# A new order of the engines' instruction lists, and the first layer's weights loaded in a transfer of their own

**Profile.** How to read it: one execution, slowest core, us unless ns; L and a number is a source line. 1 busy time by engine, 2 the same in 40 slices (tenths; PEclk the granted TensorE clock), 3 DMA queues, 4 the chain that set the end, 5 groups by cost and what they waited for, 6 DMA issues and landing times.

```text
span 240.3 us, 11015 instructions
## 1 busy us (share of the span) xinstructions
PE 198.8 (83%) x4951; PEld 152.7 (64%) x4951; DVE 128.0 (53%) x227; ACT 117.3 (49%) x306; POOL 34.9 (15%) x61
## 2 busy tenths in 40 slices
PE   2795887999799879998859889788869969997754
PEld 0564665777567659776546768466657857785643
DVE  0689999768687231188801335775252132664540
ACT  0554344344663583662573165154536874474311
POOL 4930300004301303223000110110101100200000
PEclk9999999889999999999985799999999988999965
DMA  6980000000000000000000000000000000000000
GB/s 157 389 296 0 3 5 7 3 4 0 3 3 3 3 3 0 0 3 4 4 0 5 3 4 5 5 3 3 5 3 5 1 5 0 5 3 25 25 25 22
DMA packets 3757, 6.25 MB, mean 26 GB/s; under 512 B 512, under 2 KB 2944, under 8 KB 3456
## 3 DMA queue, kind: packets, MB, share of 16 engines
q1 hardware_dynamic: 3712, 5.57, 6.9%
HBM read 5.04 MB, written 0.52 MB: 23 GB/s over the span
## 4 chain that ended last, share of the span: by engine, by line
PE 62%; DVE 15%; ACT 9%; issue 8%; DMA 2%; POOL 2%; SPq 1%; DVEq 0%; ACTq 0%; POOLq 0%
PE bank L442 31%; PE score L445 17%; PE bank L680 12%; DVE m_col_sb L946 6%; ACT probs_sb L784 3%; PE bank L655 2%; DMA xa_sb<-in_xT 2%; POOL rstd_sb L1067 2%; DVE k_heads_sb L888 1%; ACT att_sb L828 1%; ACT L784 1%; DVE probs_sb L1025 1%; DVE v_ext_sb L919 1%; DVE q_heads_sb L897 1%; DVE v_ext_sb L916 1%
## 5 line engine op out<-in xcount | busy, mean ns | idle before, releaser
L784 ACT ACTIVATE probs_sb<-score 128x1024 f32<-128x1024 f32 (+1 forms) x28 | 26.4, 963 | 33.8 <-PE score L445 33.7
L442 PE MATMUL bank<-v_ext_sb,probs_sb 128*32 128x18 f32 (+1 forms) x2176 | 29.2, 194 | 12.7 <-ACT probs_sb L784 4.9
L442 PEld LDWEIGHTS bank<-v_ext_sb,probs_sb 128*32 128x32 f32 x2176 | 25.0, 116 | 21.4 <-issue 19.4
L946 DVE TENSOR_REDUCE m_col_sb<-score 128x32 f32<-128x2048 f32 (+1 forms) x16 | 30.2, 1888 | 12.2 <-PE score L445 12.0
L442 PE MATMUL bank<-xa_sb,W_sb 128*128 128x256 f32 x64 | 20.4, 440 | 8.6 <-DMA W_sb<-in_mats 4.5
L1065 POOL TENSOR_SCALAR vare_sb<-var_sb 128x2 f32<-128x2 f32 x20 | 4.9, 245 | 154.5 <-ACT att_sb L828 154.5
L897 DVE TENSOR_TENSOR q_heads_sb<-q_kept_sb,small_sb 128x1024 f32<-128x1024 f32 x16 | 19.5, 1219 | 8.8 <-ACT q_kept_sb L793 6.5
L828 ACT ACTIVATE att_sb<-bank 128x128 f32<-128x128 f32 x40 | 10.7, 274 | 24.0 <-PE bank L680 24.0
L1010 DVE TENSOR_TENSOR att_sb<-bank,rstd_sb 128x256 f32<-128x256 f32 x20 | 8.4, 422 | 24.8 <-POOL rstd_sb L1067 24.8
L445 PE MATMUL score<-q_heads_sb,k_kept_sb 32*64 32x256 f32 x512 | 21.1, 403 | 0.4 <-issue 0.3
L888 DVE TENSOR_TENSOR k_heads_sb<-k_kept_sb,small_sb 128x1024 f32<-128x1024 f32 x12 | 14.9, 1243 | 11.1 <-ACT k_kept_sb L803 11.1
(11 more groups left out here) (120 smaller groups left out, 361.9 us busy)
## 6 DMA issues: line engine op xcount, KB each, us to landing
W_sb<-in_mats SPq DMA_DIRECT2D x1, 1152.0 KB, 8.5
W_sb<-in_mats SPq DMA_DIRECT2D x1, 1024.0 KB, 10.6
ctxT_sb<-in_ctxT SPq DMA_DIRECT2D x1, 512.0 KB, 6.2
cn_sb<-in_ctx SPq DMA_DIRECT2D x1, 512.0 KB, 11.9
hid_sb<-in_idx SPq DMA_DIRECT2D x1, 512.0 KB, 6.7
out<-attT_sb SPq DMA_DIRECT2D x4, 128.0 KB, 1.9
xa_sb<-in_xT SPq DMA_DIRECT2D x1, 384.0 KB, 5.0
W_sb<-in_mats SPq DMA_DIRECT2D x1, 320.0 KB, 3.3
```

Source lines behind the costliest of these rows:

```text
L442: return pe.matmul(o, l, r, start=start, stop=stop)
L784: act.activation(dst, src, ACT.Exp, scale=SCALE).then_inc(sem("exp"), 1)
L946: dve.tensor_reduce(o, src, AX.X, ALU.max).then_inc(sem("max"), 1)
```

**Timings so far.**

| what | value |
|---|---|
| time, median of 3 runs | 245.55 us (244.66 to 246.2) |
| the profiled execution: its time, its span | 243.14 us, 240.3 us |
| TensorE (PE) matmul busy | 198.8 us (83% of the span) |
| VectorE (DVE), ScalarE (ACT), GpSimd (POOL) busy | 128.0, 117.3, 34.9 us |
| granted TensorE clock, mean of the span | 0.944 |
| chain of work that ended last, by engine | PE 62%, DVE 15%, ACT 9%, issue 8%, DMA 2%, POOL 2%, SPq 1% |

**Task.**

```python
# x, ctx: (16, 64, 128); heads(): 16 heads of 8 features; attention(...) = softmax(q k^T / sqrt(8)) v
x = ln(x + attention(x Wq, x Wk, x Wv) Wo)                 # "sa": self attention on x
x = ln(x + attention(x Wq, ctx Wk, ctx Wv) Wo)             # "ca": head h sees every 4th key only
x = ln(x + gelu(x W1 + b1) W2 + b2)                        # "f"
kv = ctx Wt
x = ln(x + concat(x, attention(x Wq, kv, kv) Wout) Wupd)   # "l1": key mask
x = ln(x + attention(x Wq, ctx Wk, ctx Wv))                # "l2": causal
x = x + gelu(x W1 + b1) W2 + b2                            # "g"
c = rmsnorm(ctx)                                           # "l3": band mask, relu squared, no softmax
w = where(abs(key_pos - idx) <= 1, relu(rmsnorm(x) Wq (c Wk)^T / sqrt(8)) ** 2, 0)
return x + (w / max(sum(w), 1e-6)) (c Wv) Wo
```

**Modification.** The cost estimates, load times and constants of `timetable()` are other values, and a table `AHEAD` adds an offset to the urgency of 51 kinds of step; times `WORTH` (0.0054) an offset of 100 counts like 0.54 us of start time. The sequence on every engine follows from that. The matrices `sa_k` and `sa_q` come first in the weight array and have a transfer and a semaphore (`w0_loaded`) of their own; the next three (`ident`, `center`, `sa_v`) follow behind the small constants, ahead of the rest of x. The first layer's key and query projections wait for `w0_loaded` only, its value projection for `w1_loaded`. The matmuls before a layer norm (`z`) wait for the prepared weights of number 4, and only the feed-forward's for those of number 1 also, in place of all five. No arithmetic changes.

```diff
-MATS = ["ident", "center", "sa_q", "sa_k", "sa_v",
+MATS = ["sa_k", "sa_q", "ident", "center", "sa_v",
...
-FIRST_MATS, NEXT_MATS = 5, 23
+SA_MATS, FIRST_MATS, NEXT_MATS = 2, 5, 23
...
-    for n, (name, t) in enumerate((("x", 4), ("w1", 4.5), ("cols", 4.5), ("small", 5), ("patterns", 7), ("ctx", 9), ("w2", 12),
-                                   ("w3", 16), ("rest", 19))):
+    for n, (name, t) in enumerate((("x", 3.3), ("w0", 3.7), ("cols", 4.2), ("small", 4.7), ("w1", 5.5), ("x_rest", 7.),
+                                   ("patterns", 7.5), ("ctx", 9.5), ("w2", 13), ("w3", 17), ("rest", 20))):
...
-    add("dve", 1., "gammas", after=[load("w3")])
-    cms = add("act", 4., "ctx_ms", after=[load("rest")])
+    add("dve", .7, "gammas", after=[load("w3")])
+    cms = add("act", 2.4, "ctx_ms", after=[load("rest")])
...
-LEAD = 5.0
+LEAD = 5.3
 TABLE_LOAD = 1.5
-WORTH = 0.01
-SLOW = 0.9
-
-AHEAD = {}
+WORTH = 0.0054
+SLOW = 1.03
+
+AHEAD = {"out": -159, "flip_x f": 18, "v l3": -57, "q_heads sa": -30, "v l2": -45, "band": -186, "exp l3": 84,
+         "ln ca": -54, "av l2": 18, "av l1": -21, "m_row l1": -153, "x_sq l3": -63, "gelu g": 105, "v_even l3": -243,
+         "square l3": -201, "flip_x l1": 393, "k l2": -21, "z l2": -15, "divide l3": -237, "s l1": -21, "exp l1": 165,
...
+         "v_even l1": 6, "k_kept sa": 63, "m_row l2": -21, "q ca": 6, "m l1": -6}
...
             sp.dma_start(x_buf[0][:, tok(0)], a["xT"][:, tok(0)]).then_inc(sem("x_first"), 16)
-            sp.dma_start(W[:, 0:FIRST_MATS, :], a["mats"][:, 0:FIRST_MATS, :]).then_inc(sem("w1_loaded"), 16)
+            sp.dma_start(W[:, 0:SA_MATS, :], a["mats"][:, 0:SA_MATS, :]).then_inc(sem("w0_loaded"), 16)
             sp.dma_start(V[:], a["cols"]).then_inc(sem("v_loaded"), 16)
             sp.dma_start(small[:], a["small"]).then_inc(sem("small_loaded"), 16)
+            sp.dma_start(W[:, SA_MATS:FIRST_MATS, :], a["mats"][:, SA_MATS:FIRST_MATS, :]).then_inc(sem("w1_loaded"), 16)
             sp.dma_start(x_buf[0][:, GT:TOK], a["xT"][:, GT:TOK]).then_inc(sem("x_loaded"), 16)
...
                 if name == "sa":
-                    pe.wait_ge(sem("w1_loaded"), 16)
                     pe.wait_ge(sem("x_loaded" if g else "x_first"), 16)
...
                 o = take("k", name, g)
+                if name == "sa":
+                    pe.wait_ge(sem("w0_loaded"), 16)
...
                 o = take("v", name, g)
+                if name == "sa":
+                    pe.wait_ge(sem("w1_loaded"), 16)
...
-                pe.wait_ge(sem("weights_kept"), 5)
+                pe.wait_ge(sem("w1_loaded"), 16)
+                pe.wait_ge(sem("weights_kept"), nth("weights_kept", "", W_BANK[4], 4))
+                if name == "f":
+                    pe.wait_ge(sem("weights_kept"), nth("weights_kept", "", W_BANK[1], 1))
...
-                    pe.wait_ge(sem("w1_loaded" if name == "sa" else "w2_loaded"), 16)
+                    pe.wait_ge(sem("w0_loaded" if name == "sa" else "w2_loaded"), 16)
```

More of the change, by code:

```diff
@@ L94, in timetable @@
     w = [None] * 5
-    for i, (cost, kept, after) in enumerate(((2.6, .6, [load("w2")]), (2., .6, [load("w3")]), (.8, .3, [load("w3")]),
+    for i, (cost, kept, after) in enumerate(((2.6, .6, [load("w2")]), (2., .6, [load("w3")]), (.8, .3, []),
                                              (3., .7, []), (.3, .5, []))):
@@ L99, in timetable @@
         w[i] = add("dve", kept, "weights_kept", "", W_BANK[i], i, after=[x])
-    ones = add("pool", 2.5, "ones")
+    ones = add("pool", 2.5, "ones", after=[load("w1")])
     consts = add("pool", 1.5, "sel", after=[load("small")])
@@ L106, in timetable @@
     v_base["l2"] = v_base["l3"] = []
-    km = add("dve", 1.3, "key_mask", after=[load("rest")])
+    km = add("dve", .7, "key_mask", after=[load("rest")])
     bands = [add("dve", 2.8, "band", i=i, after=[load("rest"), load("small")]) for i in range(2)]
-    add("dve", 1., "gammas", after=[load("w3")])
-    cms = add("act", 4., "ctx_ms", after=[load("rest")])
+    add("dve", .7, "gammas", after=[load("w3")])
+    cms = add("act", 2.4, "ctx_ms", after=[load("rest")])
     crs = add("pool", 1.9, "ctx_rs", after=[cms])
@@ L118, in timetable @@
         for g in groups:
-            after = [load("w1"), load("x")] if name == "sa" else [load("w2"), load("ctx")]
+            x = [load("x_rest" if g else "x")]
+            after = x if name == "sa" else [load("w2"), load("ctx")]
             k_free, v_free = [], []
+            if name == "sa":
+                k_free, v_free = [load("w0")], [load("w1")]
             if name == "l3":
@@ L127, in timetable @@
             if name != "ca":
-                k = add("act", .42, "k_kept", name, g, after=[k, load("cols")] + k_free)
+                k = add("act", .42, "k_kept", name, g, after=[k, load("cols")])
             if name != "l3":
@@ L131, in timetable @@
             v = add("pe", .5, "v", name, g, after=after + v_free)
-            add("dve", 1.2 if name == "ca" else .6, "v_even", name, g, after=[v] + v_base[name] + v_free)
+            add("dve", 1.2 if name == "ca" else .6, "v_even", name, g, after=[v] + v_base[name])
             if name != "ca":
-                add("act", .6, "v_odd", name, g, after=[v] + v_base[name] + v_free)
+                add("act", .6, "v_odd", name, g, after=[v] + v_base[name])
     for g in groups:
-        k = load("x")
+        k = load("x_rest" if g else "x")
         def attention(name, k):
-            k = add("pe", .6, "q", name, g, after=[k, load("w2" if name != "sa" else "w1")])
+            k = add("pe", .6, "q", name, g, after=[k, load("w2" if name != "sa" else "w0")])
             kept = [add("act", .42, "q_kept", name, g, after=[k, load("cols")])]
@@ L175, in norm @@
             k = add("pe", 2.2 if name == "f" else .95, "z", name, g,
-                    after=[k, ("weights_kept", "", W_BANK[1], 1), ("weights_kept", "", W_BANK[4], 4)])
-            k = add("act", .7, "var", name, g, after=[k])
+                    after=[k, ("weights_kept", "", W_BANK[4], 4)] + ([("weights_kept", "", W_BANK[1], 1)] if name == "f" else []))
+            k = add("act", .62, "var", name, g, after=[k])
             k = add("pool", 1., "rstd", name, g, after=[k])
```

**Forecast.** TensorE was taken to bound the kernel, busy 198.8 of 240.3 us. Head 0.5, middle idle time 5, clock 2 and end 0.5 us sum to 8 us: 245.5 less 8 gives 237.5 us, range 229 to 247 us.

**Outcome.** The changed kernel took 226.49 us (median of 4 runs, 224.79 to 227.1) where the kernel before took 245.88 us beside it: 19.4 us less, 0.921 of the time by these two medians. On another chip, later, the changed kernel took 231.45 us against 246.74 us, 15.3 us less, a ratio of 0.941 (0.926 to 0.957). So the gain is 15 to 19 us, and faster under each reading. The profiled execution took 224.79 us with a span of 222.2 us.

The account below looks back on a forecast made before the run.

Parts of the forecast that it names:

- Faster, 237.5 us, 229 to 247 us: Whole kernel: 237.5 us predicted, range 229 to 247 us; faster by over 1% with chance 0.62, slower 0.20.
- The head is worth 0.5 us: Kernel start: first projection about 1.1 us earlier, but the ten matmuls on the rest of x start unchanged; 0.5 us.
- The looser wait before the layer norms gives nothing: Wait before the layer norms' matmuls: loosening it gives nothing, since it ended no wait of note.
- A third of 15.1 us of idle time in three windows, 5 us: TensorE's idle time in 20:40, 120:140 and 140:180: the new order wins back a third of 15.1 us, 5 us.
- the list of three places: TensorE's 41.5 us of idle time was said to lie at the head, in the middle and at the end.
- 0.5 was counted for the end: 220:240.3, TensorE idle 8.7 us: the last groups' dependent chains remain, so 0.5 us gained.
- The clock gives 2 us: 120:140, granted clock 0.74: full clock would save about 4 us of matmul time; half expected, 2 us.
- A wrong step at the head of the list costs about 252 us: TensorE's list: a late-operand step at its head opens another stretch with 4.4 us idle, 4 us of clock; about 252 us.

**Why the prediction was right in direction and too small in size.**

The main cause is the new order that the table of offsets makes. With the offsets emptied and all else of the change kept, the kernel took 247.65 us; with the new transfers and waits under the old order it took 244.23 us against 244.41 us; only with the offsets did it take 226.49 us (231.45 us on a second chip). Whether the offsets would do as much on the old cost estimates was not tried.

- *Faster, 237.5 us, 229 to 247 us.* Faster was right; the gain was about twice the 8 us of the forecast. By the medians it is 19.4 us, and 226.49 us lie 2.5 us below the range. By the ratio of 0.934 it is about 16 us, and 245.55 us times 0.934 is 229.4 us, just inside the range. On a second chip it was 15.3 us (231.45 against 246.74).
- *The head is worth 0.5 us.* Right as far as can be told: with the new transfers and waits alone no change was clear of the scatter, and the span of the profiled execution was 0.8 us shorter. One reason was wrong: the matmuls on the rest of x were to start where they did, but they started 0.9 us earlier (6.72 against 7.66 us). The lead grew to 2.7 us at the fourth layer norm and was mostly lost in the last two stretches.
- *The looser wait before the layer norms gives nothing, since it ended no wait of note.* Right under the old order, where the looser wait and the new transfers together changed nothing clear of the scatter; incomplete for the new one. No wait showed, because TensorE had projections to do meanwhile; yet the first group's operand was ready at 32.2 us and was used only at 54.9 us, behind a preparation of weights at 53.2 us. The new list has the preparation at 36.6 us and the first norm at 41.1 us, and puts another preparation (66.1 us) behind the first norms, which the old wait for all five forbids. With the preparation held back to 53.95 us in the new list the kernel took 249.8 us, but the steps held back with it then stood in a row and waited for one another; so what the early preparation is worth by itself is not shown.
- *A third of 15.1 us of idle time in three windows, 5 us.* In these windows it was about right: their idle time fell by 4.2 us (the windows hold different work in the two kernels). Over the whole span it fell by 12.5 us, where the sum had 6 (head, middle and end). The step that failed is the list of three places: the idle times that it names come to about 30 us of 41.5, and the other 11 us were put at nothing without a reason. The new order took idle time nearly everywhere, 1.5 to 3.6 us in five of six stretches (the span cut where the last group reaches each layer norm): 3.5 us of it came from 58.8:89.6, which was not counted at all, and 1.5 us from the last stretch, where 0.5 was counted for the end.
- *The clock gives 2 us.* It gave 5.6 us in the two traces: the same 4,951 matmuls took 193.2 us instead of 198.8 us at a mean granted clock of 0.977 instead of 0.944 (busy time times clock is 188.8 and 187.7 us, equal within 1%). In the trace of the changed kernel on the second chip they took 196.5 us at 0.955, with 33.7 us idle; by that trace the clock gave 2.3 us and the idle time 7.8. Less idle time and a better clock came together in the changed kernel, and in the kernels that lost the gain both went (41.8 us idle at 0.925 without the offsets).
- *A wrong step at the head of the list costs about 252 us.* Not for this list, but such lists exist: the new order to the second layer norm and the old one from there took 251.95 us. That the number agrees is chance: against the kernel before it has 1.8 us more idle time and 8.2 us more busy time, where 4.4 and 4 were named.

How the order acts: every engine takes its list in sequence, so a step whose operand or PSUM bank is not free stops all behind it. With the eight projections of one layer put back to their old places, and TensorE's other steps untouched, the kernel took 246.97 us; one of them stood 2.26 us at a bank that VectorE had yet to read, VectorE had stood 2.44 us at a copy of another of them that its list had ahead of that reading, and ScalarE stood 3.00 us at the copy of the waiting one, with a layer norm's first step behind it. With the same projections as early but they and their copies at other places it took 234.04 us, beside 231.45 us of the changed kernel. How much of the 246.97 us is such waiting, and how much the clock that was lower in later stretches (0.89 against 1.00 in one), was not separated.

A loss of 21.7 us was carried to the end: with the preparation held back the time up to the last group's first layer norm was that much longer, the next four stretches kept the new order's lengths within 1.3 us, and the last was 3.5 us longer at a lower clock.

**What to carry to other kernels.**

Where engines run fixed lists and the busiest of them has little idle time, count all of its idle time, not only the largest gaps. A step can hold a chain back for 20 us without one visible wait, because the engine does other work meanwhile (here an operand ready at 32.2 us was used at 54.9 us; what that cost is not shown). Compare when an operand was ready with when it was used. An order is one object: a part of a good list joined to another list can be worse than either (251.95 us here), and the worth of a part can't be read from that part alone. Independent work done early cost little here (234.04 us beside 231.45 us) where its buffer was free at that point of the list and its copies did not stand ahead of a waiting chain's steps in the lists of the other engines.

**What the runs showed of the hardware.**

In one trace the granted clock stayed down after TensorE's work was back. With one preparation of weights held back, TensorE was 7 tenths busy in the slice (6.3 us) before the clock fell to its lower level; the clock then stood at 0.5 in five slices from 50 us on, in which TensorE was 6, 4, 9, 4 and 9 tenths busy. In the first 76.8 us of that kernel the mean was 0.78. The Trainium skill says, on the page "TensorE: Matmul & The Clock Gate" (Part 1: The HAM clock gate), that "the default state is throttled, and activity releases the throttle"; by that rule an order that leaves gaps pays for them twice, and the trace agrees: 12.7 us more idle and 9.0 us more busy time in that stretch.

The clock also differs between executions of one program: the changed kernel's trace on the second chip has a mean of 0.955 and a span of 230.2 us, with 196.5 us busy, against 0.977, 222.2 and 193.2 us. The same last three stretches took 45.9, 45.3 and 38.8 us there, at clocks of 0.96, 0.89 and 0.91, where they took 44.0, 42.0 and 36.4 us at 1.00, 0.92 and 1.00; so two or three us between stretches of two executions can be the clock's.
